# Low-rank rows of two blocks mixed by one pair of 256-column matmuls, with the gate's work moved to suit

**Trace summary.** One profiled execution on the slowest core, in us unless ns is written; L12 is line 12 of the kernel. 1 busy time (PEld: TensorE's weight loads), 2 busy tenths in 40 slices (PEclk: granted clock), 3 DMA queues, 4 the chain that ended last, 5 costly groups with the idle time before them and its releaser, 6 DMA issues.

```text
span 606.1 us, 9230 instructions
## 1 busy us (share of the span) xinstructions
PE 600.0 (99%) x3247; PEld 536.4 (89%) x3247; DVE 391.9 (65%) x727; ACT 214.4 (35%) x403; POOL 79.7 (13%) x111
## 2 busy tenths in 40 slices
PE   8999999999999999999999999999999999999998
PEld 7999999899999999888888788788888888888887
DVE  3488998999989829200004598967474747475653
ACT  3434233346233129211111278433333333333330
POOL 2101010023000000000000005040404040303120
PEclk9999999999999999999999999999999999999999
DMA  9963220362000030200001110222131313030301
GB/s 263 263 164 92 100 72 1 43 199 89 1 1 1 1 36 1 45 1 0 0 0 35 40 30 1 50 91 79 60 88 50 96 43 109 30 121 17 101 4 71
DMA packets 57824, 37.69 MB, mean 62 GB/s; under 512 B 26684, under 2 KB 51516, under 8 KB 57796
## 3 DMA queue, kind: packets, MB, share of 16 engines
q1 hardware_dynamic: 57796, 37.31, 22.2%
HBM read 28.91 MB, written 8.39 MB: 62 GB/s over the span
## 4 chain that ended last, share of the span: by engine, by line
PE 90%; DVE 7%; ACT 2%; DMA 1%; issue 0%; POOL 0%; POOLq 0%
PE acc L1414 48%; PE acc L1551 29%; PE acc L1572 4%; PE aux L1401 2%; DVE q L1041 2%; PE acc L1574 2%; DVE qtmp L1040 1%; PE acc L1580 1%; PE acc L1581 1%; PE aux L1489 1%; DVE w_lo L945 1%; DVE hg_lo L952 1%; DMA g<-in_L_cond_W_dram 1%; PE acc L1401 1%; ACT hg_hi L611 1%
## 5 line engine op out<-in xcount | busy, mean ns | idle before, releaser
L1414 PE MATMUL acc<-hg_hi,w_hi 128*128 128x352 f32 (+2 forms) x384 | 87.2, 335 | 1.3 <-DVE w_lo L945 0.9
L1414 PE MATMUL acc<-hg_lo,w_hi 128*128 128x352 f32 (+2 forms) x384 | 85.8, 331 | 0.0
L1414 PE MATMUL acc<-hg_hi,w_lo 128*128 128x352 f32 (+2 forms) x384 | 85.6, 330 | 0.0
L1414 PEld LDWEIGHTS acc<-hg_hi,w_hi 128*128 128x128 f32 x384 | 66.3, 188 | 2.9 <-DVE w_lo L945 1.3
L1414 PEld LDWEIGHTS acc<-hg_hi,w_lo 128*128 128x128 f32 x384 | 67.3, 188 | 0.0
L1414 PEld LDWEIGHTS acc<-hg_lo,w_hi 128*128 128x128 f32 x384 | 67.2, 188 | 0.0
L945 DVE TENSOR_TENSOR w_lo<-a_t,w_hi 128x1024 fp32r<-128x1024 f32 (+2 forms) x9 | 9.9, 1105 | 82.1 <-ACT w_hi L603 82.1
L1041 DVE TENSOR_TENSOR q<-q,qtmp 128x1024 f32<-128x1024 f32 x48 | 59.5, 1240 | 1.7
L768 ACT CAST left_hi<-xr 128x512 fp32r<-128x512 f32 x64 | 39.6, 622 | 51.1 <-PE acc L1551 33.6
L539 POOL TENSOR_TENSOR xr<-xr 128x512 f32<-128x512 f32 x28 | 35.7, 1298 | 130.4 <-DVE left_lo L1190 129.1
L1551 PE MATMUL acc<-rh_a,left_hi 128*128 128x512 f32 (+1 forms) x132 | 52.7, 399 | 0.0
(11 more groups left out here) (213 smaller groups left out, 1042.5 us busy)
## 6 DMA issues: line engine op xcount, KB each, us to landing
x_st<-in_x_dram SPq DMA_DIRECT2D x64, 128.0 KB, 2.9
out_dram<-part SPq DMA_DIRECT2D x31, 256.0 KB, 2.8
g<-in_L_cond_W_dram SPq DMA_DIRECT2D x8, 512.0 KB, 7.2
w_st<-in_L_cond_W_dram SPq DMA_DIRECT2D x8, 512.0 KB, 4.6
a_t<-in_L_cond_weight_dram SPq DMA_DIRECT2D x8, 512.0 KB, 5.0
w_raw<-in_L_cond_weight_dram SPq DMA_DIRECT2D x8, 512.0 KB, 4.3
a_raw<-in_L_cond_lora_A_dram SPq DMA_DIRECT2D x5, 128.0 KB, 3.6
a_raw<-in_L_cond_lora_A_dram SPq DMA_DIRECT2D x20, 32.0 KB, 1.9
```

Of the source, the lines that this page charges most:

```text
L1414: last = pe.matmul(acc[0:a.shape[-1], slot, bank * BANK:bank * BANK + c1 - c0], a[:, k, :], b[:, k, c0:c1], start=(at == 0 and n == 0), st ...
```

**Timings so far.**

| | before |
|---|---|
| time, median of 3 runs (lowest to highest) | 607.76 us (607.49 to 609.41) |
| the profiled execution's own time | 607.86 us |
| its span | 606.1 us |
| TensorE matmul busy | 600.0 us (99%) |
| VectorE busy | 391.9 us (65%) |
| ScalarE busy | 214.4 us (35%) |
| GpSimd busy | 79.7 us (13%) |
| TensorE's share of the chain that ended last | 90% |

**Reference program.**

```python
x = x + L0(x)   # x @ W0.T + 0.5 * (x @ A0[label0]) @ B0.T        label per batch, rank 32
x = x + L1(x)   # x @ quantised(W1 + delta).T + x @ delta.T       rank 64, 8-level codebook
x = x + L2(x)   # x @ W2.T + 0.5 * (x @ A2[label2]) @ B2.T        label per batch, rank 32
x = x + L3(x)   # x @ W3.T + 2 * sum over 8 experts of gate * (x @ A3[e].T) @ B3[e].T
                # gate: softmax of the two best of x @ Wr.T + 5 at label7, rank 16 an expert
```

**Patch.** Outside the first batch, `mix` runs once for both blocks: `vt` holds both blocks' turned rows side by side and moves to another place, and the product goes to 256 adjoining columns of PSUM (`AUX_MIX`). `m_high` and `m_low` handle both blocks in one instruction each. The single mixing step stands where the second block's stood, and both `correct_others` follow the W product. The gated rows are turned to other places in PSUM, `turn_g(0)` moves from the X product of S2 into the Z product of S1, and `turn_g(1)` comes one slice later. On VectorE, S1's low part comes before `m_low`, the first gated rows' low part ahead of S4's, the second's ahead of the next rows' label columns; the next rows' second `x_turn` goes behind `out` of C22, and A11's low part comes ahead of `out` of C21 without waiting for it. On ScalarE `g_high(1)` goes ahead of the next A12's high part. The first batch keeps its order.

```diff
+        AUX_MIX = aux[:, P:3 * P]
+        AUX_GATED = (aux[:, BANK + 2 * P:BANK + 3 * P], aux[:, 3 * P:4 * P])
...
# ScalarE
-                def m_high(h):
-                    act.wait_ge(mix_done, b * 2 + (h + 1))
-                    act.copy(vm[h][:], aux_at(h, 1)).then_inc(m_hd, 1)
+                def m_high(h=None):
+                    if first:
+                        act.wait_ge(mix_done, h + 1)
+                        act.copy(vm[:, h], aux_at(h, 1)).then_inc(m_hd, 1)
+                    else:
+                        act.wait_ge(mix_done, b + 2)
+                        act.copy(vm[:].rearrange("p h r -> p (h r)"), AUX_MIX).then_inc(m_hd, 1)
...
                 left_high(b, "S2")
-                m_high(0)
                 v_high(1)
                 done("M2")
                 left_high(b, "S1")
-                m_high(1)
+                m_high()
                 exponential(0)
...
                 copy_part("M5", "Z")
+                g_high(1)
                 if ahead:
                     left_high(b, "A12", 1)
-                g_high(1)
                 copy_part("M7", "X")
# VectorE
                 left_low(b, "S2")
-                m_low(0)
                 v_low(1)
+                left_low(b, "S1")
+                m_low()
                 best_two(0)
-                m_low(1)
                 gated(0)
-                left_low(b, "S1")
                 best_two(1)
+                g_low(0)
                 left_low(b, "S4")
                 gated(1)
-                g_low(0)
                 if ahead:
                     x_turn(b, 0, 1)
+                g_low(1)
+                if ahead:
                     sel_low(b + (E_FIRST + 1))
                 out("C11", "Y", "F11", "M1")
                 if ahead:
                     left_low(b, "A12", 1)
-                g_low(1)
-                if ahead:
-                    x_turn(b, 1, 1)
                     left_low(b, "A11", 1)
                 out("C21", "W", "F21", "M7")
                 if ahead:
+                    out("C22", "X", "F22", "M5")
+                    x_turn(b, 1, 1)
                     left_low(b, "A21", 1)
-                    out("C22", "X", "F22", "M5")
                     left_low(b, "A22", 1)
                     out("C12", "Z", "F12", "M6")
# TensorE
-                def mix(h):
-                    pe.wait_ge(v_split, b * 2 + (h + 1))
+                def mix(h=None):
+
+                    pe.wait_ge(v_split, h + 1 if first else b * 2 + 2)
                     pe.wait_ge(tsel_ready, b * 2 + 2)
-                    pe.matmul(aux_at(h, 1), tsel_h[:], vt[:], start=True, stop=False, skip_group_check=True)
-                    pe.matmul(aux_at(h, 1), tsel_l[:], vt[:], start=False, stop=True,
-                              skip_group_check=True).then_inc(mix_done, 1)
+                    at, rows = (aux_at(h, 1), vt[:, h]) if first else (AUX_MIX, vt[:].rearrange("p h r -> p (h r)"))
+                    pe.matmul(at, tsel_h[:], rows, start=True, stop=False, skip_group_check=True)
+                    pe.matmul(at, tsel_l[:], rows, start=False, stop=True, skip_group_check=True).then_inc(mix_done, 1)
...
                 product("Y", "A12", "B21", range(1), start=True)
-                mix(0)
+                if first:
+                    mix(0)
                 product("Y", "A12", "B21", range(1, 2))
                 turn_v(1)
                 product("Y", "A12", "B21", range(2, HALF)).then_inc(step_done, 1)
-                correct_others(0)
-
                 if first:
+                    correct_others(0)
                     pe.wait_ge(acc_free, 2 + PASSES)
+
                 wait_out("C21")
                 product("W", "A22", "T4", range(1), start=True)
                 mix(1)
                 product("W", "A22", "T4", range(1, HALF)).then_inc(step_done, 1)
+                if not first:
+                    correct_others(0)
                 correct_others(1)
...
                 product("X", "S2", "T2", range(3))
-                turn_g(0)
+                if first:
+                    turn_g(0)
                 product("X", "S2", "T2", range(3, HALF)).then_inc(step_done, 1)
...
-                product("Z", "S1", "T1", range(HALF), start=True).then_inc(step_done, 1)
+                product("Z", "S1", "T1", range(2), start=True)
+                if not first:
+                    turn_g(0)
+                product("Z", "S1", "T1", range(2, HALF)).then_inc(step_done, 1)
...
-                product("X", "S3", "T3", range(1))
+                turn_at = 1 if first else 2
+                product("X", "S3", "T3", range(turn_at))
                 turn_g(1)
-                product("X", "S3", "T3", range(1, HALF)).then_inc(step_done, 1)
+                product("X", "S3", "T3", range(turn_at, HALF)).then_inc(step_done, 1)
```

More of the change, by code:

```diff
@@ L223, in build @@
         tsel_h, tsel_l = place("tsel_h", 36864, [P, P], F32R), place("tsel_l", 37376, [P, P], F32R)
-        vm = [place(f"vm{h}", 37888 + 512 * h, [P, P], F32R) for h in range(2)]
+        vm = place("vm", 37888, [P, 2, P], F32R)
         hgt_h = [place(f"hgt_h{h}", 38912 + 512 * h, [P, P], F32R) for h in range(2)]
         hgt_l = [place(f"hgt_l{h}", 39936 + 512 * h, [P, P], F32R) for h in range(2)]
-        v_sb, vt = place("v_sb", 40960, [P, 2, 2 * R]), place("vt", 41472, [P, P], F32R)
+        v_sb, vt = place("v_sb", 40960, [P, 2, 2 * R]), place("vt", 35840, [P, 2, P], F32R)
         hg = place("hg", 32768, [P, E, RE])
@@ L250, in aux_at, with gated_at @@
             return aux[:, h * BANK + n * P:h * BANK + (n + 1) * P]
+        AUX_MIX = aux[:, P:3 * P]
+        AUX_GATED = (aux[:, BANK + 2 * P:BANK + 3 * P], aux[:, 3 * P:4 * P])
+        def gated_at(first, h):
+            return aux_at(h, 2) if first else AUX_GATED[h]
         w3_in = [sem(f"w3_in{k}") for k in range(KT)]
@@ L591, in _ @@
                 select_both(l0, l2)
-                pool.wait_ge(mix_done, b * 2)
+                pool.wait_ge(mix_done, b + 1)
                 mixer(l2)
@@ L854, in v_high @@
                     act.wait_ge(v_tr, b * 2 + (h + 1))
-                    act.copy(vt[:], aux_at(h, 0)).then_inc(v_hd, 1)
-                def m_high(h):
-                    act.wait_ge(mix_done, b * 2 + (h + 1))
-                    act.copy(vm[h][:], aux_at(h, 1)).then_inc(m_hd, 1)
+                    act.copy(vt[:, h], aux_at(h, 0)).then_inc(v_hd, 1)
+                def m_high(h=None):
[5 more added lines that the diff above has]
+                        act.copy(vm[:].rearrange("p h r -> p (h r)"), AUX_MIX).then_inc(m_hd, 1)
                 def g_high(h):
                     act.wait_ge(g_tr, b * 2 + (h + 1))
-                    act.copy(hgt_h[h][:], aux_at(h, 2)).then_inc(g_hd, 1)
+                    act.copy(hgt_h[h][:], gated_at(first, h)).then_inc(g_hd, 1)
                 def exponential(h):
@@ L1262, in v_low, with m_low @@
                     dve.wait_ge(v_hd, b * 2 + (h + 1))
-                    dve.tensor_tensor(vt[2 * R:], aux_at(h, 0)[2 * R:], vt[2 * R:].bitcast(F32),
+                    dve.tensor_tensor(vt[2 * R:, h], aux_at(h, 0)[2 * R:], vt[2 * R:, h].bitcast(F32),
                                       ALU.subtract).then_inc(v_split, 1)
[L1266 to L1269, removed]
+                def m_low(h=None):
+                    if first:
+                        dve.wait_ge(m_hd, h + 1)
+                        low, mixed = vm[2 * R:, h], aux_at(h, 1)
+                    else:
+                        dve.wait_ge(m_hd, b + 2)
+                        low, mixed = vm[2 * R:].rearrange("p h r -> p (h r)"), AUX_MIX
+                    dve.tensor_tensor(low, mixed[2 * R:], low.bitcast(F32), ALU.subtract).then_inc(m_split, 1)
                 def g_low(h):
                     dve.wait_ge(g_hd, b * 2 + (h + 1))
-                    dve.tensor_tensor(hgt_l[h][:], aux_at(h, 2), hgt_h[h][:].bitcast(F32),
+                    dve.tensor_tensor(hgt_l[h][:], gated_at(first, h), hgt_h[h][:].bitcast(F32),
                                       ALU.subtract).then_inc(g_split, 1)
@@ L1579, in finish @@
                     cols, at = slice(half * HD + c.start, half * HD + c.stop), BANKS[bank][:, c]
-                    pe.matmul(at, vm[h][:], vb_hi[:, cols], start=False, stop=False, skip_group_check=True)
-                    pe.matmul(at, vm[h][:], vb_lo[:, cols], start=False, stop=False, skip_group_check=True)
+                    pe.matmul(at, vm[:, h], vb_hi[:, cols], start=False, stop=False, skip_group_check=True)
+                    pe.matmul(at, vm[:, h], vb_lo[:, cols], start=False, stop=False, skip_group_check=True)
                     three(at, (hgt_h[h][:], hgt_l[h][:]), (b3_hi[half][:, c], b3_lo[:, cols]),
@@ L1587, in turn_v @@
                     turn_tile(aux_at(h, 0), v_sb[:].rearrange("p u c -> p (u c)")).then_inc(v_tr, 1)
-                def mix(h):
-                    pe.wait_ge(v_split, b * 2 + (h + 1))
+                def mix(h=None):
```

(15 more changed lines are left out.)

**Effect.** New time over old: 0.997, so close to no change.

| | before | after |
|---|---|---|
| time, median | 607.76 us (8 runs, 607.35 to 609.41) | 606.02 us (8 runs, 605.89 to 606.29) |
| ratio to before, 95% interval | | 0.997 (0.9959 to 0.9981) |
| span of the profiled execution | 606.1 us | 604.0 us |
| TensorE matmul busy | 600.0 us | 597.3 us |
| TensorE matmuls | 3247 | 3233 |

The change takes 1.74 us off the median. Fourteen matmuls fewer are the two saved in each of seven batches; VectorE does the same amount of work in another order.

What follows compares the result with a forecast made beforehand. The prediction took TensorE to bound the stretch, busy for 99% of the span. It summed 1.4 us for the mixing, a little for the stall and a little lost to 606.3 us, range 605.2 to 607.6.

Steps and rivals of the forecast that it cites:

- TensorE bounds the stretch: In the changed stretch TensorE is busy 99% of the span; only columns taken off it or short stalls between rows count.
- The price of a mixing pair: Mixing step: a narrow pair costs 0.22 us, two pairs 0.44, the wide pair 0.24; 1.4 us freed in seven batches.
- Losses in the gate chain: Later first gate on VectorE: slack of 0.3 to 0.6 us at the turns, about 0.1 us lost in some batches.
- The stall that might go: First finishing matmul, 0.49 us against 0.39: its stall may go, 0.1 us a batch at best, not in every batch.
- The way to be slower: Both gate chains miss their turns by about 0.3 us in seven batches: 4.2 us lost, near 610.5 us; chance of slower 0.12.
- its likeliest case: Whole kernel: a time within 0.3% of the kernel before, chance 0.55.

**Why the prediction was right, and which terms were off.**

**The cause.** The gain is the width of the mixing matmuls. With the changed kernel's mixing step made narrow again (four matmuls of 128 columns in place of two of 256) and all else kept, the time went from 606.02 us back to 607.73 us; the kernel before took 607.76 us. With the new order of the small parts put into the kernel before, by itself, the time was 607.37 us, 0.9997 of that kernel's (0.9988 to 1.0006).

**TensorE bounds the stretch: right.** The forecast was that only what is taken off TensorE counts, since its rows stand back to back. Two matmuls fewer in each of seven batches shortened each of them by 0.20 to 0.24 us (the second batch by 0.32 us, with a stall that went), while VectorE's busy time stayed at 392 us.

**The price of a mixing pair: right.** The forecast took 0.44 us a batch for the two narrow pairs and 0.24 us for the wide one, 1.4 us in seven batches. From the first mixing matmul to the second product matmul behind it, less one product step of 0.23 us, the rows show 0.44 us for the four narrow ones and 0.24 us for the two wide ones. So a matmul of 128 columns took 0.11 us of TensorE's time and one of 256 columns 0.12 us. Twice the columns for 0.01 us more is what the change buys.

Why 128 columns cost nearly as much as 256 was not tested. Every matmul here has a weight load of its own. Where narrow matmuls follow each other the loads start 0.11 us apart, although two such matmuls start 0.06 us apart once, so the beat of the loads is a likely reason. The Trainium skill (TensorE: Matmul & The Clock Gate, section "LDWEIGHTS (loading the stationary operand)") puts a load at its columns divided by 1.2 in ns, 107 ns for 128; the 0.11 us between these loads agrees, while the record of a single load lasts 0.19 us. But 0.11 us is not the time of every load of 128 columns. While the weights are folded, the kernel before turns tiles with loads of 128 columns, of 8 rows or of 128. Six loads of 8 rows start between 9.60 and 9.91 us of its timeline, 0.06 us apart; seven of 128 rows between 205.39 and 206.04 us, 0.11 us apart. The first stand between matmuls of 8 columns, the others between matmuls of 128. Whether the rows loaded or the columns streamed make the difference no run here shows, and so it stays open whether the load alone sets the price of a narrow matmul.

**Losses in the gate chain: the term that was off.** The forecast let the later gate cost about 0.1 us in some batches, from an estimated slack of 0.3 to 0.6 us at the turns and copies of the gated rows. No such wait came, and the changed batches run at 29.56 us, one like the other. The estimate took the 3.9 us from the gate's first sum to its gated rows in batch 1 of the kernel before. Two things stood between them there: the low part of the second block's mixed rows, and a wait of 0.3 us inside the gating. VectorE, in batch 1 before (start us, duration us):

```profile
407.02 0.29 DVE L1268 TENSOR_TENSOR vm<-aux,vm 64x128 fp32r<-64x128 f32 x1
...
408.00 0.21 DVE L1293 TENSOR_SCALAR gate<-gate 128x1 f32<-128x1 f32 x1 [0.30 <-DVE gate L1292]
```

The later batches before have no such wait and took 3.5 to 3.6 us. The change takes the low part out from between, which shortens each by a further 0.3 us: to 3.5 us in batch 1, where the wait is still there, and to 3.2 to 3.3 us behind it. The changed kernel's timeline in batch 3, VectorE, ScalarE and TensorE (start us, duration us):

```profile
466.94 0.30 DVE L1295 TENSOR_TENSOR hl<-acc,hl 128x136 f32<-128x136 f32 x1 [1.28 <-PE acc L1618]
...
469.95 0.29 DVE L1313 TENSOR_TENSOR hg<-hl,gate 128x128 f32<-128x128 f32 x1
...
471.14 0.27 PE L1414 MATMUL aux<-ident,hg 128*128 128x128 f32 x1
...
471.45 0.27 ACT L874 CAST hgt_h<-aux 128x128 fp32r<-128x128 f32 x1
...
471.83 0.29 DVE L1287 TENSOR_TENSOR hgt_l<-aux,hgt_h 128x128 fp32r<-128x128 f32 x1 [0.30 <-ACT hgt_h L874]
...
472.64 0.40 PE L1593 MATMUL acc<-vb_hi,vm 128*128 128x512 f32 x1
...
474.12 0.29 DVE L1313 TENSOR_TENSOR hg<-hl,gate 128x128 f32<-128x128 f32 x1
...
475.16 0.27 PE L1414 MATMUL aux<-ident,hg 128*128 128x128 f32 x1
...
475.76 0.29 DVE L1287 TENSOR_TENSOR hgt_l<-aux,hgt_h 128x128 fp32r<-128x128 f32 x1
...
476.64 0.39 PE L1593 MATMUL acc<-vb_hi,vm 128*128 128x512 f32 x1
```

The first gate takes 470.24 - 466.94 = 3.3 us. Its gated rows are ready 0.90 us before their turn, and their low part 0.52 us before the first finishing matmul, ahead of which TensorE waits for it. For the second gate it is 0.75 and 0.59 us. In batch 1, the tightest, the four are 0.66, 0.44, 0.67 and 0.59 us. So the room at the copies was about as estimated and at the turns larger. The 0.1 us entered as lost had no row behind it: with that much room at every place nothing had to wait.

**The stall that might go: right in size, and in one batch alone.** The forecast allowed 0.1 us a batch at best, not in every batch, for a late low part ahead of the first finishing matmul. Only the second batch (batch 1) had it: its step fell from 29.88 to 29.76 us with the new order alone. The late low part fits: in the kernel before it ended 0.07 us before the stretched matmul's start there, and 0.33 us or more before in the later batches, where none is stretched. With the new order alone it ended 2.3 us before.

**The way to be slower: averted by the order.** The rival was that the later gate misses the turns, for a loss of 4.2 us. With the wide step and the old order of the parts the kernel took 618.71 us: TensorE waited 1.7 us at most, seven times, for the low part of the first gated rows. The risk was real and larger than priced. But no gated rows missed their turn: they were ready 0.65 us or more before it. The loss came through that low part's place in VectorE's list, and the new order takes it away.

**The sum.** From the first batch's `others` to the last matmul the kernel lost 1.72 us: 1.52 us by the width (the narrow variant against the changed kernel) and 0.20 us for the rest, of which the one stall is about 0.1 us; the last 0.1 us was not traced to a cause. The forecast of 606.3 us was 0.28 us above the measured median: the width gave 1.52 us where it had 1.4, and it had written off a little to waits that did not come. The drop of 0.29% lies just inside the 0.3% of its likeliest case. The interval of the ratio, 0.9959 to 0.9981, is a drop of 0.19 to 0.41%, so that it fell on this side of 0.3% is luck.

**What to carry to other kernels.**

Where one engine's rows stand back to back, price a small matmul by the steps between starts at the same place in the trace, with the delay of the row behind it, and not by its columns or its recorded duration. Look for two narrow matmuls that use the same weights, and price the join by such steps: in this trace 128 columns took 0.11 us, 256 took 0.12 us and 512 took 0.23 us. Joining two of 128 columns saved 0.10 us; joining two of 256 would by the same steps save 0.01 us (an estimate from these three numbers, not run). Joining two blocks' work makes the later one set the time for both, so follow each chain behind it through the in-order lists of the other engines: the same join ran 12.7 us slower (618.71 us in one run, against 606.02) when a small subtraction stayed behind a longer job.

**What the runs showed of the hardware.**

A matmul of 128 columns between others took 0.11 us, the delay of the product behind it included, and one of 256 columns 0.12 us. Loads of 128 columns of weights started 0.11 us apart between narrow matmuls of 128 columns, and 0.06 us apart where they had 8 rows and stood between matmuls of 8 columns. The four 136-column corrections cost the same in a row (a step of 29.56 us) as in two pairs (29.54 us, one run). The Trainium skill (TensorE: Matmul & The Clock Gate, section "Back-to-back issue gap") gives about 81 ns for 128 columns and about 131 ns for 512 in a sustained stream of loads and matmuls; here it was 0.11 us and 0.23 us, and the measurement decides for this kernel.
